# Attention and mixture of experts on eight cores: the token-table product at the head of the next iteration, one residual buffer, and weight lanes in a pattern of eight slots

## The edit

The token-table product `tok_mm` and its addition `tok_add` of tile `t-3` now stand at the head of iteration `t`, ahead of `rank`; before, those of tile `t-2` stood in the middle of iteration `t`. The one-hot matrices leave the buffer of k for a place of their own. The residual keeps one buffer, and the last tile a place in lane 2. `ORDER`, the first blocks of the lanes and the experts that they hold at the start are changed; the loop issues a weight load ahead of the gathers; for early tiles the first gate chunk goes ahead of `ogb`.

```diff
-LANE_FIRST = (0, 15, 29, 39)
-LANE_HOLDS = (0, 3, 6)
-ORDER = [0, 1] * 4 + [0] + [1, 2, 0] * 10
+LANE_FIRST = (0, 25, 15)
+LANE_HOLDS = (0, 5, 3)
+ORDER = ([0, 1, 2] * 2 + [0, 1]) * 5
+ORDER = ORDER[:NS]
...
-        XF = [WORK[:, i * 2048:(i + 1) * 2048].bitcast(F32) for i in range(2)]
+        xf = WORK[:, 0:2048].bitcast(F32)
+        xfm = WORK[:, 2048:3072]
+        q2 = WORK[:, 3072:4096]
...
-        ROWH = [kr[:, 0:128], kr[:, 128:256]]
+        xf15 = BIG[:, 2 * LANE:2 * LANE + 2048].bitcast(F32)
+        ROWH = [xfm[:, 0:128], xfm[:, 128:256]]
... sync_engine
-            for t in range(2):
-                e.dma_start(out=XF[t], in_=x_h[cs(t), :]).then_inc(XIN[t], 16)
-            for t in range(2, NT):
-                e.wait_ge(s["v_xp"], t - 1)
-                e.dma_start(out=XF[t % 2], in_=x_h[cs(t), :]).then_inc(XIN[t % 2], 16)
-                e.dma_start(out=xrow[cs(t - 2), :], in_=xpt[:, cs(t - 2, 1024)]).then_inc(s["d_xr"], 16)
+            for t in range(NT - 1):
+                if t > 0:
+                    e.wait_ge(s["v_xp"], t)
+                else:
+                    e.wait_ge(s["p_v"], 1)
+                e.dma_start(out=xf, in_=x_h[cs(t), :]).then_inc(s["x_in"], 16)
+                if t > 0:
+                    e.dma_start(out=xrow[cs(t - 1), :], in_=xpt[:, cs(t - 1, 1024)]).then_inc(s["d_xr"], 16)
...
             e.wait_ge(s["p_g"], 4 * NT)
+            e.dma_start(out=xf15, in_=x_h[cs(NT - 1), :]).then_inc(s["x15_in"], 16)
             preload(e, 1, 0, wit)
             preload(e, 1, WROW, wot)
-            preload(e, 2, 0, wit)
...
             e.wait_ge(s["v_xp"], NT)
             e.dma_start(out=xrow[cs(NT - 1), :], in_=xpt[:, cs(NT - 1, 1024)]).then_inc(s["d_xr"], 16)
+            preload(e, 2, 0, wit)
... pool_engine
                 e.wait_ge(s["v_pos"], t + 1)
-                e.wait_ge(s["v_kd"], min(t + 3, NT))
-                e.wait_ge(s["p_kt"], min(t + 3, NT))
...
                 e.wait_ge(s["v_hb"], j + 1)
+                if nxt:
+                    load_win(nxt[0])
                 while ahead < min(NS, 6 + 2 * j, j + 10):
...
-                if nxt:
-                    load_win(nxt[0])
... pe_engine, gk(n)
+                if n >= 4:
+                    e.wait_ge(s["v_tk"], n - 3)
... gcb(n)
-                if n >= 3:
-                    e.wait_ge(s["v_tk"], n - 2)
... tok_mm(r)
                 if r + 3 < NT:
-                    e.wait_ge(s["v_gs"], r + 4)
+                    e.wait_ge(s["a_lg"], r + 2)
... the loop of TensorE
                 at_mm(t, 1)
+                if t >= 3:
+                    tok_mm(t - 3)
                 if t >= 2:
                     rank(t - 2)
...
-                if t >= 2:
+                if t == NT - 1:
                     tok_mm(t - 2)
...
+                if n < NPRE:
+                    g(n, 0)
                 ogb(t)
                 if n < NT:
                     qtr(n)
-                    g(n, 0)
+                    if n >= NPRE:
+                        g(n, 0)
... the loop of VectorE
                 mask(t, 1)
+                if t >= 3:
+                    e.wait_ge(s["p_pre"], t - 1)
+                    tok_add(t - 3)
...
-                if t >= 2:
+                if t == NT - 1:
                     tok_add(t - 2)
```

More of the change, by code:

```diff
@@ L32 @@
 NPRE = 6
-SEMS = ["c_const", "c_small", "c_tab", "c_pre0", "c_pre1", "c_pre2",
-        "x_in0", "x_in1", "o0_out", "o1_out", "o2_out", "v_init", "v_wo",
+SEMS = ["c_const", "c_small", "c_tab", "x15_in", "c_pre0", "c_pre1", "c_pre2",
+        "x_in", "o0_out", "o1_out", "o2_out", "v_init", "v_wo",
         "p_gk", "a_sp1", "v_sp", "p_gc", "v_gs", "a_dec", "p_gcb", "a_eq", "v_dm", "a_d", "v_dd",
@@ L108, in build_nc @@
         EQ = WORK[:, 15872:16384]
-        q2 = WORK[:, 16384:17408]
-        ROWH = [kr[:, 0:128], kr[:, 128:256]]
-        COLO = [kr[:, 256:384], kr[:, 384:512]]
-        COHI = [kr[:, 512:640], kr[:, 640:768]]
+        junk = WORK[:, 16384:17408]
+        xf15 = BIG[:, 2 * LANE:2 * LANE + 2048].bitcast(F32)
+        ROWH = [xfm[:, 0:128], xfm[:, 128:256]]
+        COLO = [xfm[:, 256:384], xfm[:, 384:512]]
+        COHI = [xfm[:, 512:640], xfm[:, 640:768]]
         XG = [BIG[:, 55296 + i * 1024:55296 + (i + 1) * 1024] for i in range(10)]
@@ L190, in build_nc @@
         block = E(nc.Block())
-        XIN = [s["x_in0"], s["x_in1"]]
         OOUT = [s["o0_out"], s["o1_out"], s["o2_out"]]
@@ L255, in sync_engine @@
                 e.dma_start(out=dst[:, :], in_=src).then_inc(s["c_const"], 16)
-            e.wait_ge(s["p_v"], 1)
-            for t in range(2):
-                e.dma_start(out=XF[t], in_=x_h[cs(t), :]).then_inc(XIN[t], 16)
-            for t in range(2, NT):
-                e.wait_ge(s["v_xp"], t - 1)
-                e.dma_start(out=XF[t % 2], in_=x_h[cs(t), :]).then_inc(XIN[t % 2], 16)
-                e.dma_start(out=xrow[cs(t - 2), :], in_=xpt[:, cs(t - 2, 1024)]).then_inc(s["d_xr"], 16)
+            for t in range(NT - 1):
[6 more added lines that the diff above has]
+                    e.dma_start(out=xrow[cs(t - 1), :], in_=xpt[:, cs(t - 1, 1024)]).then_inc(s["d_xr"], 16)
             e.wait_ge(s["c_tab"], 16 * 4 * NE)
@@ L830, in rms @@
                 e.drain()
-                e.activation(xpt[:, t * 1024:t * 1024 + 512], OB[h % 2], AF.Square, accum_out=rh[:, 0:1])
+                e.activation(junk[:, 0:512], OB[h % 2], AF.Square, accum_out=rh[:, 0:1])
                 e.drain()
@@ L851, in sumsq @@
                 e.drain()
-                e.activation(xpt[:, cs(r, 1024)], XF[r % 2], AF.Square, accum_out=stv[:, 8:9]).then_inc(s["a_sq"], 1)
+                e.activation(junk, xf if r < NT - 1 else xf15, AF.Square, accum_out=stv[:, 8:9]).then_inc(s["a_sq"], 1)
             def rstd(r):
@@ L993, in k_out @@
                     e.wait_ge(s["v_kd"], n)
-                    e.wait_ge(s["p_tk"], n - 2)
                 e.tensor_copy(k_place(n)[:, cs(i, 512)], k_bank(n, i)).then_inc(s["v_k"], 1)
@@ L1048, in res @@
                 e.wait_ge(s["p_wo"], 2 * r + 1 + half)
-                x = XF[r % 2]
-                if half == 0:
-                    e.wait_ge(XIN[r % 2], 16 * (r // 2 + 1))
+                x = xf if r < NT - 1 else xf15
+                if half == 0 and r < NT - 1:
+                    e.wait_ge(s["x_in"], 16 * (r + 1))
+                elif half == 0:
+                    e.wait_ge(s["x15_in"], 16)
                 e.scalar_tensor_tensor(x[:, cs(half, 512)], PAH[half], 1.0, x[:, cs(half, 512)],
@@ L1071, in norm @@
                 e.wait_ge(s["a_rstd"], r + 1)
-                e.tensor_scalar(xpt[:, cs(r, 1024)], XF[r % 2], stv[:, 4:5], stv[:, 10:11],
+                e.tensor_scalar(xpt[:, cs(r, 1024)], xf if r < NT - 1 else xf15, stv[:, 4:5], stv[:, 10:11],
                                 ALU.add, ALU.mult).then_inc(s["v_xp"], 1)
```

## The program it belongs to

```python
# per sequence: 2048 tokens, width 1024, 4 heads, dk 256, dv 512
q, k, v = x @ Wq, x @ Wk, x @ Wv
gk = log_sigmoid(x @ Wgk + bgk) / 16          # one decay per head and token
# chunked linear attention with state S:
#   o = (q k^T * decay, lower triangle) v + (q * exp(gc)) S
#   S = exp(gt) * S + (k * exp(gt - gc))^T v
o = rmsnorm(o) * gnorm_w * silu(x @ Wg)
x = layernorm(x + o @ Wo)
# mixture of experts, 8 experts, 2 per token
probs = softmax(x @ router_w); top_p, top_e = top_k(probs, 2)
h = gelu(x @ w_in[e] + b_in[e])               # for each token and chosen expert
y = (h @ w_out[e] + b_out[e]) * p
x = layernorm(x + sum of y over the 2 experts)
```

## The kernel as it stood

| | us |
|---|---|
| time, median of 3 runs (lowest, highest) | 1128.82 (1127.79, 1131.05) |
| the profiled execution's own time | 1139.03 |
| its span, slowest core (core 5) | 1137.5 |
| spans of the 8 cores | 1117.3 to 1137.5 |
| TensorE busy | 945.9 (83%) |
| VectorE busy | 558.3 (49%) |
| ScalarE busy | 436.3 (38%) |
| GpSimd busy | 267.9 (24%) |
| load of x for the residual, issue to landing, median | 13.2 |
| chain that ended last: TensorE, DMA, VectorE, ScalarE | 67%, 7%, 6%, 6% |

### Its profile

The page is one execution under the profiler, slowest core; times in us unless marked ns, Lnnn a source line. Parts: engine busy times, 40 slices in busy tenths (PEclk is TensorE's granted clock), DMA queues, the critical chain, the costliest instruction groups (busy, mean ns, idle before and its releaser), DMA issues.

```text
span 1137.5 us, 18632 instructions; the slowest of 8 cores (1117.3 to 1137.5 us)
## 1 busy us (share of the span) xinstructions
PE 945.9 (83%) x5570; PEld 478.3 (42%) x5570; DVE 558.3 (49%) x1386; ACT 436.3 (38%) x865; POOL 267.9 (24%) x316
## 2 busy tenths in 40 slices
PE   4866999999999999999999953878899899999200
PEld 1432444444554454545545521434355455554100
DVE  1222766676556555665566554223233344343486
ACT  1212555555454545455545520212122222222276
POOL 6000221213201110111011114232233334321471
PEclk9996999999999999999999975767799999999755
DMA  9999999999999999980000764263463922642385
GB/s 137 170 190 171 125 135 118 112 128 148 123 132 113 131 138 126 108 109 29 29 28 2 218 236 129 57 238 108 145 230 103 352 63 77 233 143 89 110 289 211
DMA packets 49279, 157.28 MB, mean 138 GB/s; under 512 B 14304, under 2 KB 14560, under 8 KB 46624
## 3 DMA queue, kind: packets, MB, share of 16 engines
q0 software_dynamic: 34640, 110.43, 56.4%
q1 hardware_dynamic: 14544, 45.67, 12.0%
HBM read 342.98 MB, written 60.56 MB: 355 GB/s over the span
## 4 chain that ended last, share of the span: by engine, by line
PE 67%; DMA 7%; DVE 6%; ACT 6%; issue 6%; DVEq 2%; ACTq 2%; POOL 2%; another core or an unknown queue 1%; POOLq 0%; SPq 0%
PE PA L444 25%; PE PA L559 8%; PE PC L756 5%; PE PD L757 5%; DMA BIG<-wit,WORK 5%; PE T L412 3%; PE PA L732 3%; PE PA L734 3%; PE PB L732 3%; PE PB L734 3%; DMA BIG<-wq 2%; DVEq L972 1%; ACT BIG L937 1%; PE T L438 1%; PE PB L412 1%
## 5 line engine op out<-in xcount | busy, mean ns | idle before, releaser
L444 PE MATMUL PA<-BIG,xptm 128*128 128x512 bf16 x1536 | 360.9, 385 | 34.1 <-DMA BIG<-wq 18.5
L444 PEld LDWEIGHTS PA<-BIG,xptm 128*128 128x128 bf16 x1536 | 147.9, 100 | 197.7 <-issue 45.5
L756 PE MATMUL PC<-BIG,WORK 128*128 128x512 bf16 x312 | 123.1, 395 | 1.4 <-ACT WORK L932 1.4
L757 PE MATMUL PD<-BIG,WORK 128*128 128x512 bf16 x312 | 123.1, 395 | 0.0
L559 PE MATMUL PA<-BIG,WORK 128*128 128x512 bf16 x512 | 122.2, 383 | 0.0
L928 ACT ACTIVATE WORK<-WORK 128x1024 bf16<-128x1024 f32 x39 | 41.2, 1057 | 180.0 <-DVE WORK L1307 180.0
L346 POOL TENSOR_SCALAR WORK<-iota_s,pk 128x128 bf16<-128x128 bf16 x32 | 19.3, 603 | 384.8 <-DVE pk L1123 383.9
L363 POOL DMA_INDIRECT BIG<-wot,WORK x39 | 38.6, 990 | 205.5 <-DVE WORK L1322 204.7
L732 PE MATMUL PA<-BIG,WORK 128*128 128x512 bf16 x160 | 65.4, 409 | 10.1 <-DMA BIG<-wit,WORK 10.1
L1321 DVE TENSOR_TENSOR WORK<-PC,BIG 128x512 bf16<-128x512 f32 x39 | 26.9, 691 | 92.0 <-PE PD L757 92.0
L732 PE MATMUL PB<-BIG,WORK 128*128 128x512 bf16 x152 | 63.2, 416 | 9.7 <-DMA BIG<-wit,WORK 9.7
(11 more groups left out here) (214 smaller groups left out, 1583.3 us busy)
## 6 DMA issues: line engine op xcount, KB each, us to landing
wit<-win POOLq DMA_DIRECT2D x8, 2048.0 KB, 120.3
wot<-wout POOLq DMA_DIRECT2D x8, 2048.0 KB, 137.1
yrow<-WORK SPq DMA_DIRECT2D x39, 256.0 KB, 2.0
WORK<-x SPq DMA_DIRECT2D x16, 512.0 KB, 13.2
out<-BIG SPq DMA_DIRECT2D x16, 512.0 KB, 4.3
BIG<-wit SPq DMA_DIRECT2D x3, 2304.0 KB, 16.1
BIG<-wot SPq DMA_DIRECT2D x3, 2304.0 KB, 17.3
xptm<-xt POOLq DMA_DIRECT2D x16, 256.0 KB, 50.5
```

What stands on the lines that cost most here:

```text
L444: i = e.matmul(dst, x_chunk(n, c), W[:, base + cs(c, 512).start:base + cs(c, 512).stop], start=(c == 0), stop=(c == 7))
L756: e.matmul(PC[:, :], hc, wout_of(j, c * 1024, 512), start=(c == 0), stop=(c == 7))
L757: i = e.matmul(PD[:, :], hc, wout_of(j, c * 1024 + 512, 512), start=(c == 0), stop=(c == 7))
```

## Timing with the edit

New time over old: 0.9914, so faster.

The changed kernel takes 1123.44 us (median) against 1131.08 us for the kernel before on the same chip: ratio 0.9914, 95% interval 0.9887 to 0.9942. It is faster by 0.9%, and the time lies above the forecast's range. Beside other kernels on one chip it came out the same: 1124.24 us, ratio 0.9905 (0.9876 to 0.9935).

The account below looks back on a forecast made before the run. The prediction took TensorE as running almost all of the attention loop, then the expert stage, interrupted by weight loads. It summed 1128.8 - 12 - 8 = about 1109 us and predicted 1108 us, 8 times in 10 between 1095 and 1120.

Parts of the forecast that it names:

- the loop's term: Attention loop: moving the token product and its addition to the head of the iteration wins 12 us.
- the expert stage's term: Expert stage: shorter waits for input weights and a higher clock win 8 us.
- The product's move wins 12 us in the loop: Attention loop: TensorE's 15.2 us of waits for addition and decay sums go; VectorE is delayed 0.41 us an iteration; 12 us won.
- The single residual buffer costs no wait: Attention loop: x starts loading after the norm, lands in 13.2 us (at most 14.1), and is wanted after 19 us.
- The slack of 19 us: Attention loop: time from the load of x beginning at 439 us to x being wanted at 459 us.
- The weight load ahead of the gathers helps: Expert stage: issuing the weight load before two gathers of 1 us each helps; no separate gain given.
- The eight-slot pattern and the clock win the rest of 8 us: Expert stage: the pattern leaves three blocks at the long waits; 8 us counted as won by waits and clock.
- The slowest core meets one or two gaps of two, at 5 to 7 us each: Expert stage: expert boundaries probably fall on one or two gaps of two on the slowest core, 5 to 7 us each.
- The gain by waits and clock: Expert stage: 8 us won from 19.8 us of input-weight waits and a clock of 0.81 after them.
- The price of a wait: Expert stage, adverse case: each late gap of two costs 7 us plus a fall of the clock.
- the adverse case of the forecast: Slowest core meets three or four late gaps of two and the table's addition takes back the loop's gain: about 1134 us.

## Review

### Why the prediction was right about the loop and wrong about the expert stage

The forecast was 1108 us (1095 to 1120), as the sum of 12 us won in the attention loop and 8 us in the expert stage. Measured is 1123.4 us against 1131.1. The direction was right, the size wrong. **The main cause: the loop won about what was forecast, 10.6 us, and the expert stage won nothing beside it, because the eight-slot pattern (the order 0, 1, 2, 0, 1, 2, 0, 1 in which the stage's 39 blocks, called slots, take the three weight buffers, called lanes) only moved the waits for weights, mostly to the later slots where a lane is used again after two slots.** Those waits are 19.4 us, mean of the cores, against 19.5 before, and 25.2 us on the slowest core. The kernel fell by 7.6 us by its medians and 9.7 us by its ratio, so the loop's gain is all of it; of the 15 us that the forecast missed, the loop's term accounts for little over 1 us, the kernel before, which was 2.3 us slower in this comparison, for 2.3, and the expert stage's term for the rest. The longest expert stage did fall, from 354.9 to 349.3 us, but the first is from an execution 10 us above the median.

- *The product's move wins 12 us in the loop.* Right, in part by luck: the forecast's own figures, 15.2 us of waits less 13 delays of 0.41 us, give 9.9 us, and it does not say how they become 12. With the product and its addition alone put back in the middle, the loop took 548.8 us (mean of the cores) instead of 536.5, and the kernel 1.0006 of the kernel before. The 15.2 us of waits before were gone; 6.9 us (core 6) of a new wait for ScalarE's copy of q took a part back.
- *The single residual buffer costs no wait.* Missed, by little. The slack of 19 us was read from a late iteration. The early ones are shorter and leave about 13.4 us from the start of the norm, and the load, issued 0.9 us after it, takes 13.4 us in the median. So VectorE waited for x four times, 2.04 us at most, 5.1 us together on core 6. All of the loop's change but the product's move costs 1.7 us (548.8 against 547.1 us); how much of it is these waits is not shown.
- *The weight load ahead of the gathers helps.* Right in the mean, and it was the one gain in the expert stage. With the old order of lanes in both, loads first gave a stage of 334.8 us (mean) and 0.9805 of the kernel before; gathers first gave 341.0 us and 0.9881. On the longest core the two differ by 0.5 us only (345.7 and 346.2 us).
- *The eight-slot pattern and the clock win the rest of 8 us.* This is the step that failed. With the old order put back alone the kernel took 1115.5 us, 0.9805 of before; the changed kernel, 1124.2 us, 0.9905, on two chips, each beside runs of the kernel before with a median of 1135 us. The new order costs 4.2 us of stage against loads-first in the old order (339.0 to 334.8 us, mean; the same kernel profiled twice gave 339.0 and 339.5), and about 9 us of the kernel by the medians. The intervals of the two ratios (0.9706 to 0.9904 and 0.9876 to 0.9935) just overlap; but on one and the same chip, too, the old order took 1120.0 us even with the gathers first, against 1124.2 us.
- *The slowest core meets one or two gaps of two, at 5 to 7 us each.* The size was about right, the number was not. Core 6, now the slowest, met three, of 6.2, 7.6 and 6.2 us, and another wait of 3.8 us at the last slot, whose gap is three. The second of them falls on no expert boundary: its load moves next to nothing and stood in the queue behind another lane's real weights, asked for a slot earlier. With lane 2's load asked for three slots ahead instead of five, that wait was gone. The Trainium skill, "DMA: Bandwidth & Descriptors", section "Two DMAs through the same engine are not ordered", says that within one queue of one engine descriptors start in order; the traces agree, as the near-empty load asked for at 830.75 us let its product start only at 843.11 us.
- *The gain by waits and clock was taken from one core.* The forecast rested on core 5, the slowest of one profile, whose clock was 0.76 from 700 to 850 us. Cores 0 and 6 had 0.90 there in the same execution, and that execution took 1139 us where the median was 1129. The forecast took core 5's 0.81 from 820 to 835 us as a price of its waits. But core 4 had 0.81 in that stretch too and already from 730 to 760 us, before its first long wait, and core 0 had 1.00 there after 16.6 us of waits, more than core 5's 15.8. So that clock did not follow the waits, and fewer waits could not be counted on to win it back. Core 5 did win 28.6 us of expert stage (354.9 to 326.3 us); cores 2, 3 and 6 lost 12.5, 7.0 and 10.1 us, and the metric follows the slowest.
- *The price of a wait.* Each of the three long waits of core 6 also costs the clock: 0.50 for 5 us behind it, so that the slot takes 10.1 to 10.6 us instead of 7.8. That term was in the adverse case of the forecast and not in its sum.

The first half of the forecast's adverse case, three or four late gaps of two on the slowest core, is what happened. Its time, 1134 us, was too high, since the loop kept its gain. That gaps of two carry the cost is supported by the lanes strictly in turn (14, 13 and 12 blocks): 1105.3 us, 0.9742 of before, an expert stage of 326.6 us on its longest core instead of 349.3, and 5.1 us of waits for weights instead of 19.4, mean of the cores. That run shifts the expert boundaries among the lanes too, so how much of its gain is the gaps alone stays open.

### What to carry to other kernels

Where the time is that of the slowest core and the work depends on data, list the waits of every core by slot before and after, not those of the core that was slowest in one profile. A schedule of buffers is judged by its shortest gap: count what lies between the moment when the queue really issues the load and its use, and what real transfers stand ahead of it in the queue, since an empty load waits for them too. A slack read in one iteration holds only for iterations of that length.

### What the runs showed of the hardware

Behind a wait of 6.2 us the granted clock of TensorE was 0.50 for 5 us, about 2.3 us more for the slot; before the wait it was 1.00. A clock of 0.81 stood on cores 4 and 5 of one execution from 820 to 835 us, while the six other cores had 1.00 in dense work too, and on core 4 it stood ahead of its first long wait. And an indirect load that fetches next to nothing let its product start only 12.4 us after its issue (830.75 to 843.11 us), with the DMA engines at a share of 0.96 from 820 to 835 us and 0.89 from 836 to 840 us.
